# Radial layers for two groups at once, four slots and longer lags in the second edge loop of a two-layer graph network

### Which function is being tuned?

```python
h = gelu(edge_scalar_attr @ W_mlp1 / sqrt(8))      # [E, 8] -> [E, 64]
h = gelu(h @ W_mlp2 / sqrt(64))                    # [E, 64]
w00, w01, w10, w11 = h @ Wp_00, h @ Wp_01, h @ Wp_10, h @ Wp_11
e0, e1 = feat0[edge_src], feat1[edge_src]          # 32 and 32 x 3 values
mid0 = concat([w00 * e0 * ea0, w11 * sum(e1 * ea1, -1)])
mid1 = concat([(w01 * e0)[:, :, None] * ea1, w10[:, :, None] * e1 * ea0])
n0 = segment_sum(mid0, edge_dst, N)
n1 = segment_sum(mid1, edge_dst, N)
```

### Which lines change?

Indices and radial inputs are loaded for a lot of four groups, into two slots. Both radial layers and both gelus run once for two groups (512 columns). One-hot rows, values, scaled weights and `w_ps` have four slots. Weights are made at k-4, values at k-6, sums at k-8, accumulation at k-9. The rows ring keeps its eight slots. The new one-hot and value slots are laid over tiles that the second loop no longer needs, `tile_base` is widened to 128 partitions for that, and `y` of the stage between moves into the lent part of the accumulator.

```diff
-CONV_ND = 4
+LENT = (FC + 1 + 4 * 2) * NB * P // (2 * D)
+LOT = 4
...
+        self.idx = ctx.enter_context(nc.sbuf_tensor("ahead_idx", [P, 2, LOT * TG], I32))
+        self.radial = ctx.enter_context(nc.sbuf_tensor("ahead_radial", [2 * RADIAL, 2, LOT, GE // 2], F32))
...
+    def load_idx(self, eng, lot):
+
+        eng.dma_start(self.idx[:, lot.slot(2), :], self.q["src_tiles"][:, bass.ds(lot.index(LOT * TG), LOT * TG)]).then_inc(self.idx_loaded[lot.slot(2)], 16)
+
+    def load_radial(self, eng, lot):
 
         for half in range(2):
-            eng.dma_start(self.radial[half * RADIAL:(half + 1) * RADIAL, k.slot(CONV_ND), :],
-                          self.q["radialT"][:, bass.ds(k.index(GE, half * (GE // 2)), GE // 2)]).then_inc(self.radial_loaded[k.slot(CONV_ND)], 16)
+            eng.dma_start(self.radial[half * RADIAL:(half + 1) * RADIAL, lot.slot(2), :, :],
+                          self.q["radialT"][:, bass.ds(lot.index(LOT * GE), LOT * GE)].rearrange("r (g h e) -> r g h e", g=LOT, h=2)[:, :, half, :]
+                          ).then_inc(self.radial_loaded[lot.slot(2)], 16)
 
     def gather(self, pool, k):
 
-        b = k.slot(CONV_ND)
-        pool.wait_ge(self.idx_loaded[b], k.uses(CONV_ND, 16))
-        pool.sem_inc(self.pool_turn, 1)
+        lot, j = every(k, LOT), k.at % LOT
+        if j == 0:
+            pool.wait_ge(self.idx_loaded[lot.slot(2)], lot.uses(2, 16))
+            pool.sem_inc(self.pool_turn, 1)
         for t in range(TG):
             pool.indirect_dma_start(self.rows[:, k.slot(U), t, :], None, self.q["feat"][:, :],
-                                    bass.IndirectOffsetOnAxis(ap=self.idx[b][:, t:t + 1], axis=0)
+                                    bass.IndirectOffsetOnAxis(ap=self.idx[:, lot.slot(2), j * TG + t:j * TG + t + 1], axis=0)
                                     ).then_inc(self.rows_gathered[k.slot(U)], 16)
+
+
+def every(k, n):
+
+    return Step(k.at // n, k.i, k.stride // n)
...
-            for k in range(CONV_ND):
-                ahead.load_idx(sp, Step(k))
-                ahead.load_radial(sp, Step(k))
+            for lot in range(2):
+                ahead.load_idx(sp, Step(lot))
+                ahead.load_radial(sp, Step(lot))
...
-        ND = CONV_ND
+        NV = 4
         HE = GE // 2
         DX = 2 * D
         acc, rows, radial, edge4 = ahead.acc, ahead.rows, ahead.radial, ahead.edge4
         idx_loaded, radial_loaded, rows_gathered, edge4_loaded = ahead.idx_loaded, ahead.radial_loaded, ahead.rows_gathered, ahead.edge4_loaded
-        onehot = tile("onehot", [P, 2, TG, P])
-        hid1 = tile("hid1", [2 * HID, 2, HE])
-        hid2 = tile("hid2", [2 * HID, 2, HE])
-        scaled = tile("scaled", [P, 2, TG, 2 * MUL])
+        def tiles(ap, f):
+            return ap.rearrange("p (t f) -> p t f", f=f)
+
+        spare = sb["tile_base"][:, :].bitcast(F32)
+        onehot = [tiles(sb["W1"][:, :], P), sb["W2"][:, :, :], tiles(sb["node_rows"][:, 0:TG * P], P), tiles(spare[:, TG * DX:TG * DX + TG * P], P)]
+        hid1 = tile("hid1", [2 * HID, 2, 2 * HE])
+        hid2 = tile("hid2", [2 * HID, 2, 2 * HE])
+        scaled = [tiles(sb["node_rows"][:, TG * P:TG * P + TG * 2 * MUL], 2 * MUL), tiles(sb["W_lr"][:, :], 2 * MUL), tiles(sb["b_lr"][:, :], 2 * MUL), tile("scaled", [P, TG, 2 * MUL])]
         dots = tile("dots", [P, TG, 3, MUL])
         dot = tile("dot", [P, 2, TG, MUL])
         scal = tile("scal", [P, TG, MUL])
-        vals = tile("vals", [P, 2, TG, DX])
-        hid1_ps = bank("hid1_ps", [2 * HID, GE])
-        hid2_ps = bank("hid2_ps", [2 * HID, GE])
-        w_ps = bank("w_ps", [P, 2, TG, D])
+        vals = [tiles(spare[:, 0:TG * DX], DX)] + [tile(f"vals{b}", [P, TG, DX]) for b in range(1, NV)]
...
+        w_ps = bank("w_ps", [P, NV, TG, D])
...
-        TAIL = 5
+        HIDDEN2, WEIGHTS, VALUES, SUMS = 2, 4, 6, 8
+        TAIL = SUMS + 1
         PRODUCTS = 5
+        LOTS = (G - 2) // LOT + 2
...
             def body(k, live):
-                if not live(0) or (isinstance(k.i, int) and k.at < ND):
+                if not live(0) or k.at % LOT != 1 or (isinstance(k.i, int) and k.at < LOT):
                     return
-                at_least(sp, rows_gathered[k.back(ND).slot(NX)], k.back(ND).uses(NX, 16 * TG))
-                ahead.load_idx(sp, k)
-                at_least(sp, hid1_ready, k.back(ND).uses())
-                ahead.load_radial(sp, k)
+                done, coming = k.back(2), every(k, LOT).back(-1)
+                sp.wait_ge(rows_gathered[done.slot(NX)], done.uses(NX, 16 * TG))
+                ahead.load_idx(sp, coming)
+                sp.wait_ge(hid1_ready, every(k.back(1), 2).index())
+                ahead.load_radial(sp, coming)
...
-                    if live(4):
-                        g = k.back(4)
+                    if live(SUMS):
+                        g = k.back(SUMS)
                         pe.wait_ge(vals_ready, g.uses())
                         pe.wait_ge(onehot_ready, g.uses())
                         at_least(pe, acc_steps, g.back(2 if wins == 1 else 1).uses(1, 2 * wins))
                         for t in range(TG):
                             to = sums_ps[:, g.slot(2), 0:DX] if wins == 1 else sums_ps[:, t // 2, t % 2 * DX:(t % 2 + 1) * DX]
-                            last = nc.tensor.matmul(to, onehot[:, g.slot(2), t, :], vals[:, g.slot(2), t, :], start=wins > 1 or t == 0, stop=wins > 1 or t == TG - 1)
+                            last = nc.tensor.matmul(to, onehot[g.slot(NV)][:, t, :], vals[g.slot(NV)][:, t, :], start=wins > 1 or t == 0, stop=wins > 1 or t == TG - 1)
                         last.then_inc(sums_ready, 1)
-                    if live(2):
-                        g = k.back(2)
-                        pe.wait_ge(gelu2_ready, g.uses())
-                        at_least(pe, vals_ready, g.back(2).uses())
+                    if live(WEIGHTS):
+                        g = k.back(WEIGHTS)
+                        pe.wait_ge(gelu2_ready, every(g, 2).uses())
+                        at_least(pe, vals_ready, g.back(NV).uses())
                         for c in range(2):
-                            last = nc.tensor.matmul(w_ps[:, g.slot(2), c:TG:2, :], hid2[:, g.slot(2), c * P:(c + 1) * P], sb["Wp"][:, :, :], start=True, stop=True)
+                            cols = slice((g.at % 2 * 2 + c) * P, (g.at % 2 * 2 + c + 1) * P)
+                            last = nc.tensor.matmul(w_ps[:, g.slot(NV), c:TG:2, :], hid2[:, every(g, 2).slot(2), cols], sb["Wp"][:, :, :], start=True, stop=True)
                         last.then_inc(w_ready, 1)
-                    if live(1):
-                        g = k.back(1)
-                        pe.wait_ge(gelu1_ready, g.uses())
-                        at_least(pe, gelu2_ready, g.back(1).uses())
-                        nc.tensor.matmul(hid2_ps[:, 0:HE], sb["mlp2"][:, :], hid1[:, g.slot(2), :], start=True, stop=True).then_inc(hid2_ready, 1)
-                    if live(0):
-                        pe.wait_ge(radial_loaded[k.slot(ND)], k.uses(ND, 32))
-                        at_least(pe, gelu1_ready, k.back(1).uses())
-                        nc.tensor.matmul(hid1_ps[:, 0:HE], sb["mlp1"][:, :], radial[:, k.slot(ND), :], start=True, stop=True).then_inc(hid1_ready, 1)
+                    if live(HIDDEN2) and k.at % 2 == 0:
+                        pair = every(k.back(HIDDEN2), 2)
+                        pe.wait_ge(gelu1_ready, pair.uses())
+                        at_least(pe, gelu2_ready, pair.back(1).uses())
+                        nc.tensor.matmul(hid2_ps[:, :], sb["mlp2"][:, :], hid1[:, pair.slot(2), :], start=True, stop=True).then_inc(hid2_ready, 1)
+                    if live(0) and k.at % 2 == 0:
+                        pair, lot = every(k, 2), every(k, LOT)
+                        pe.wait_ge(radial_loaded[lot.slot(2)], lot.uses(2, 32))
+                        at_least(pe, gelu1_ready, pair.back(1).uses())
+                        nc.tensor.matmul(hid1_ps[:, :], sb["mlp1"][:, :], radial[:, lot.slot(2), k.at % LOT:k.at % LOT + 2, :].rearrange("r g e -> r (g e)"),
+                                         start=True, stop=True).then_inc(hid1_ready, 1)
                 steps(pe, G, PEEL, U, TAIL, body)
...
-                if live(2):
-                    g = k.back(2)
+                if live(WEIGHTS + 1):
+                    g = k.back(WEIGHTS + 1)
                     act.wait_ge(w_ready, g.uses())
-                    at_least(act, vals_ready, g.back(2).uses())
+                    at_least(act, vals_ready, g.back(NV).uses())
                     for t in range(TG):
-                        nc.scalar.activation(scaled[:, g.slot(2), t, :], w_ps[:, g.slot(2), t, 0:2 * MUL], ACT.Copy,
+                        nc.scalar.activation(scaled[g.slot(NV)][:, t, :], w_ps[:, g.slot(NV), t, 0:2 * MUL], ACT.Copy,
```

(109 more changed lines are left out.)

### What does the profiler show before the change?

One profiled execution on the slowest core, in us unless ns is written; L12 is line 12 of the kernel. 1 busy time (PEld: TensorE's weight loads), 2 busy tenths in 40 slices (PEclk: granted clock), 3 DMA queues, 4 the chain that ended last, 5 costly groups with the idle time before them and its releaser, 6 DMA issues. The chain is left out here.

```text
span 5777.4 us, 82753 instructions
## 1 busy us (share of the span) xinstructions
PE 3822.6 (66%) x14828; PEld 2551.2 (44%) x14828; DVE 2987.7 (52%) x8179; ACT 1732.1 (30%) x5040; POOL 3450.1 (60%) x3353
## 2 busy tenths in 40 slices
PE   3566666666666666666665776867677677677676
PEld 2234333443344343343444554545454455455455
DVE  3234443444344444444576666746565566566566
ACT  1133333333333333333442222212222222222222
POOL 4455555555555555555355767767676677676673
PEclk6777777887787778778888878878787788787788
DMA  5333333333333343333211111111111111111111
GB/s 170 99 103 105 97 102 103 104 103 104 105 102 106 103 108 105 98 107 104 76 50 39 45 44 44 44 44 45 44 44 45 43 43 44 41 45 44 45 45 40
DMA packets 395171, 430.81 MB, mean 75 GB/s; under 512 B 194932, under 2 KB 286840, under 8 KB 394378
## 3 DMA queue, kind: packets, MB, share of 16 engines
q0 software_dynamic: 103168, 211.49, 14.0%
q1 hardware_dynamic: 291722, 216.82, 14.0%
HBM read 411.19 MB, written 16.78 MB: 74 GB/s over the span
## 5 line engine op out<-in xcount | busy, mean ns | idle before, releaser
L557 POOL DMA_INDIRECT attn_xl_rows<-xl,attn_idx x1612 | 1526.9, 947 | 1254.1 <-DVE attn_msg L750 731.8
L174 POOL DMA_INDIRECT ahead_rows<-feat,ahead_idx x1612 | 1769.1, 1097 | 806.4 <-issue 517.1
L608 PE MATMUL attn_sums_ps<-attn_msg,attn_onehot 128*128 128x136 f32 x3224 | 583.3, 337 | 885.4 <-ACT attn_onehot L649 416.9
L1129 PE MATMUL conv_sums_ps<-conv_vals,conv_onehot 128*128 128x256 f32 x3224 | 910.1, 431 | 40.3 <-issue 30.0
L608 PEld LDWEIGHTS attn_sums_ps<-attn_msg,attn_onehot 128*128 128x128 f32 x3224 | 515.2, 236 | 925.4 <-DVE c_acc_attn L691 544.2
L1136 PE MATMUL conv_w_ps<-c_Wp,conv_hid 128*128 128x256 f32 x1612 | 503.5, 442 | 609.1 <-ACT conv_hid L1166 377.5
L1160 ACT ACTIVATE conv_scaled<-conv_w_ps,c_xT 128x64 f32<-128x64 f32 x1612 | 374.7, 315 | 1649.4 <-remote 802.4
L756 DVE TENSOR_TENSOR attn_leaky<-attn_pre_ps,attn_fifth 128x512 f32<-128x512 f32 x403 | 277.3, 688 | 1068.9 <-issue 554.2
L1129 PEld LDWEIGHTS conv_sums_ps<-conv_vals,conv_onehot 128*128 128x128 f32 x3224 | 644.2, 210 | 281.7 <-issue 173.8
L642 ACT ACTIVATE attn_fifth<-attn_pre_ps 128x512 f32<-128x512 f32 x403 | 238.5, 592 | 1702.1 <-remote 1077.6
L1136 PEld LDWEIGHTS conv_w_ps<-c_Wp,conv_hid 128*128 128x128 f32 x1612 | 349.2, 223 | 704.7 <-ACT conv_hid L1166 400.1
(11 more groups left out here) (165 smaller groups left out, 4551.7 us busy)
## 6 DMA issues: line engine op xcount, KB each, us to landing
c_xT<-in_attrT SPq DMA_DIRECT2D x403, 256.0 KB
attn_rel<-rel_group SPq DMA_DIRECT2D x403, 126.0 KB
attn_xl_rows<-xl,attn_idx POOLq DMA_INDIRECT x1612
ahead_rows<-feat,ahead_idx POOLq DMA_INDIRECT x1612
ahead_radial<-in_radialT SPq DMA_DIRECT2D x806, 8.0 KB
attn_xr_win<-xr_parts SPq DMA_DIRECT2D x403, 31.5 KB
attn_limit<-limit SPq DMA_DIRECT2D x403, 16.0 KB
ahead_idx<-in_src_tiles SPq DMA_DIRECT2D x403, 2.0 KB
```

Source lines behind the costliest of these rows:

```text
L174: pool.indirect_dma_start(self.rows[:, k.slot(U), t, :], None, self.q["feat"][:, :], bass.IndirectOffsetOnAxis(ap=self.idx[b][:, t:t + 1], ...
L557: pool.indirect_dma_start(xl_rows[:, b, t, :], None, q["xl"][:, :], bass.IndirectOffsetOnAxis(ap=idx[:, s.slot(2), j * TG + t:j * TG + t + ...
L608: last = nc.tensor.matmul(to, onehot[:, g.slot(2), t, :], msg[:, g.slot(2), t, :, :].rearrange("p h o -> p (h o)"), start=wins > 1 or t == ...
L1129: last = nc.tensor.matmul(to, onehot[:, g.slot(2), t, :], vals[:, g.slot(2), t, :], start=wins > 1 or t == 0, stop=wins > 1 or t == TG - 1)
```

### What were the times without the change?

| | |
|---|---|
| time, median of 3 | 5746.73 us (5741.51 to 5765.79) |
| profiled execution, its own time | 5779.16 us |
| its span | 5777.4 us |
| PE / PE weight load busy | 3822.6 us (66%) / 2551.2 us (44%) |
| DVE / ACT busy | 2987.7 us (52%) / 1732.1 us (30%) |
| POOL busy | 3450.1 us (60%) |
| mean granted TensorE clock | 0.798 |

### What was predicted before the run?

The prediction took GpSimd's gathers to bound the second loop. Minus 0.70 us for index waits, plus 0.15 us for contention, gave 403 x 0.55 = 222 us saved, to about 5525 us, range 5400 to 5700.

### What happened to the run time?

Run time went up by 0.58%.

The changed kernel takes 5790.06 us in the median of 24 runs (5761.31 to 5830.69), the kernel before 5759.05 us in 24 runs beside it (5713.10 to 5789.67). The ratio is 1.0058, with a 95% interval of 1.0038 to 1.0077: 0.6% slower where 4% faster was forecast. The profiled execution took 5764.73 us, its span is 5762.6 us.

A forecast was written before the change was run, and what follows sets the result against it.

The forecast's parts named there:

- That GpSimd sets the pace: Second loop: gathers 4.37, gaps 1.25 and index waits 0.70 us fill GpSimd's time, 6.32 us a group.
- minus 0.70 us a group for the index waits: Second loop: indices requested a whole lot ahead keep SyncE's stands from GpSimd, saving 0.70 us a group.
- The term for contention: Second loop: gathers are slower beside a busy VectorE; more overlap adds back 0.15 us a group.
- That the rows ring of eight, and four slots behind it, absorb stands of up to about two groups: Second loop: these buffers cover the other engines' stands, read as 10 to 20 us; no separate time term.
- The way to the other side: Second loop: more or longer stands, row-slot waits, 0.3 us a group more, about 5870 us; slower by over 0.5%: 0.09.

### Why was the prediction wrong?

**That GpSimd sets the pace.** Right as far as it goes: in both kernels gathers, gaps and one kind of wait fill all of GpSimd's time in the second loop. (The prediction's 6.32 us a group divides that time by VectorE's 380 groups; GpSimd gathered 376.5, at 6.37 us each.) But the prediction read each part of that sum as one that can be taken out alone, and they are tied to one another.

**The main cause.** While GpSimd issues gathers in a long row, 1.25 us apart, the other engines hardly move. Such a stretch is called a stand here. In the one read, TensorE's increments reach VectorE and ScalarE up to 34 us after the matmuls, and SyncE's register instructions last 0.70 us. They go on when GpSimd pauses. The wait for indices was such a pause. With it gone, a stand lasted until the full ring of row slots made GpSimd pause: 0.60 us a group of waits for row slots stand where 0.70 us of waits for indices stood, gathers take 0.24 us a group more, gaps 0.07 us less, and GpSimd's group went from 6.37 to 6.45 us. Over 403 groups that is about 30 us, beside the 31 us measured (5759 to 5790 us). These parts come from one execution of each kernel, and executions of the changed kernel spread over 69 us, so they show what took the place of the index wait, and the sizes only roughly.

Three runs tie the stands to the gathers. With the gathers of every second group left out the kernel took 4750 us, at 3.80 us a group and without a stand. With GpSimd allowed three groups ahead of VectorE's values instead of eight the longest stand fell from 33.9 to 13.8 us. With one small fill behind each gather (typical distance 1.45 us), and all of the computation kept, the time was 0.9966 of the kernel before, where the changed kernel had 1.0058, although GpSimd had 0.33 us more work per gather; waits of the accumulation with no named releaser went from 756.4 to 2.6 us. The distance alone is not what decides: with the same fill and about 30% less work on VectorE the typical distance was 1.44 us, and those waits were 1068.2 us again.

**The step that failed: minus 0.70 us a group for the index waits.** The prediction took GpSimd's waits for indices off its time. They went, as forecast, but 0.60 us a group of waits for free row slots took their place. The kernel before with indices in lots of four, and nothing else of the change, shows it alone: 0.76 us a group of row-slot waits, and 1.0040 of the time before. The longer pipeline with indices one group at a time also lost its index waits (0.3 us in all), and measured 1.0018. So the wait was the end of a stand, not its own cost.

**The term for contention.** For slower gathers beside a busier VectorE the prediction added back 0.15 us a group. The direction was right and the size short. A gather took 1103 ns before and 1164 ns after, 0.24 us for four. It takes 1435 ns beside a full VectorE and 961 ns beside one with about 30% of its work left out. Of the changed kernel's 219 gathers over 1.8 us (3200 to 5500 us), 199 end during VectorE's first accumulation operation, which follows its `tensor_tensor` operations. The Trainium skill, page "SBUF — State Buffer", section "SBUF: two separate sides", says that VectorE and GpSimd share one pair of ports as an exclusive lock, and that an operation of VectorE with two SBUF inputs holds it against a GpSimd operation that reads SBUF. The trace agrees in its pattern: a gather, which reads its indices from an SBUF tile, takes 2.24 us beside the `tensor_tensor` operations, most of which read two SBUF tiles, and 0.95 us when it starts beside the accumulation, which reads its sums from PSUM. That the port is the reason was not tested apart.

**That the rows ring of eight, and four slots behind it, absorb stands of up to about two groups.** This took stands for events of a given length. Their length grows with how far GpSimd may still run: the longest was 13.8 us at a lead of three groups and 33.9 us at eight. Deeper buffers did not shorten them: the longest was already 25.7 us in the kernel before, where the prediction had 10 to 20 us, and 35.3 us with the longer pipeline and indices one group at a time. The lead is not all: with the lighter VectorE and a lead of eight the longest was 13.9 us.

**The way to the other side.** As its strongest way to a slower kernel the prediction named longer stands with the new lags, and waits for row slots instead of indices. That is what came, at 31 us, or 0.08 us a group, and not the 0.3 us a group that it priced.

**What stays open.** Why TensorE's increments and the instructions come late is not shown. Refetching of the loops' code does not fit: from 3100 to 5690 us the instruction queues of the changed kernel moved 8 packets, 0.08 MB, while each engine went some 50 times around its loop. (The Trainium skill, page "Runtime: NRT & Kernel Launch", section "Instruction fetch mechanics", says that a taken branch out of the window that is held forces a fetch by DMA; a fetch at each turn of a loop is not in this trace.) It is not the rows: with 64 instead of 128 rows a gather, the distance stayed at 1.62 us. Nor is it settled what a gather costs in the long run. In all seven kernels with every gather and no fill the mean distance was 1.59 to 1.63 us, which looks like a pace that GpSimd runs ahead of and the others then stand for; with the fill and a lighter VectorE together it was 1.53 us, nearly all of it GpSimd's own work. What the fill does (its length, or GpSimd's wait for it before the next one) was not taken apart, and why its effect on the late increments goes when VectorE's work is cut is not known. The runs with half of the gathers and with half of the rows are single executions.

### What carries over to other kernels?

A wait that fills a gap in the engine that sets the pace is worth its length only if nothing else rests on the pause. Take it out alone, cheaply, and see whether it comes back under another name. Count groups by the same engine on both sides before comparing: 6.32 us by VectorE's count and 6.45 us by GpSimd's differ more than the kernels do. If engines that do not depend on one another start again in the same microsecond, look at who stopped just before, and try to slow that one down: here a small fill behind each gather took 0.9% off the changed kernel, where a longer pipeline (1.0018 of the time before), larger index loads (1.0040) and a lighter VectorE (1.0119) gained nothing.

### What did the runs show of the hardware that was not expected?

- Long rows of gathers issued 1.25 us apart by GpSimd hold up the others: SyncE's and VectorE's register instructions last 0.70 to 1.39 us instead of 0.03 to 0.19 us, and TensorE's increments come up to 34 us late in the stand read. ScalarE's, TensorE's and GpSimd's own register instructions never lasted over 0.3 us between 3200 and 5600 us of the changed kernel.
- With a fill behind each gather (1.45 us apart) none of 5647 register instructions lasted over 0.3 us; with the same fill and a lighter VectorE (1.44 us apart) 138 of 5280 did.
- This goes with the number of gathers: half of the rows in each left it (5820 us beside 5847 us for the kernel before), half of the gathers ended it (4750 us beside 5754 us).
- The mean distance of the gathers was 1.59 to 1.63 us in seven kernels, with gathers of 961 to 1164 ns and whether GpSimd paused for indices or for row slots.
- VectorE's work of 3.8 us a group lets two gathers through, the second stretched from 0.95 to 2.24 us.
- The mean granted clock was 0.78 to 0.81 in the loop with the stands, and also 0.79 with the fill, where TensorE waited for other reasons. With half of the gathers it was 1.00, at 99% TensorE busy.
